# The class products of the first attention as 32x32 tiles

### What is the reference?

```python
emb_k = tab_vk[idx_v] + tab_hk[idx_h]      # by row distance and column distance
emb_v = tab_vv[idx_v] + tab_hv[idx_h]
attn = einsum('bhqd,bhkd->bhqk', q, k) * scale
attn = attn + einsum('bhqd,qkd->bhqk', q, emb_k) * scale
attn = softmax(attn)
out = einsum('bhqk,bhkd->bhqd', attn, v)
out = out + einsum('bhqk,qkd->bhqd', attn, emb_v)
return out.reshape(B, N, C) @ w_proj + b_proj
```

### What does the change do?

Both class products take their weights straight from the loaded tables, in which each table stands once for each of the four quarters of the partitions. For each class there are four matmuls in place of one, from 32 partitions of tokens to the same 32 partitions of the bank. POOL no longer clears or fills the 128 x 128 matrices, and these have no memory any more. TensorE waits for the load of the key tables instead of for POOL's copies; the small copy into `va0` keeps a semaphore of its own.

```diff
--- before.py
+++ after.py
@@ -465,10 +465,9 @@
         xnT0 = early("xnT0", [EC, 2, NTW])
         base, QT0, KT0 = early("q0_scaled", [128, HG * NT]), early("QT0", [128, HG * NT]), early("KT0", [128, HG * NT])
         wide_q, wide_k = early("wq0_by_head", [EC, 2, HG, 128]), early("wk0_by_head", [EC, 2, HG, 128])
-        key_classes, value_classes = (early(f"{n}_classes", [128, CLASSES, 128]) for n in ("key", "value"))
         va0 = early("va0", [128, IMAGES, HEADS // 2, HP])
         wide_cleared, wide_ready = sem("qk0_weights_cleared"), sem("qk0_weights_by_head")
-        tables_spread, KEYS_SPREAD, ROWS_SPREAD, ALL_SPREAD = sem("class_tables_spread"), 4, 5, 9
+        v0_classes = sem("v0_position_rows")
         UT0, OT0 = early("UT0", [128, HG, NT]), early("OT0", [128, HG, NT])
         pads0, pads1 = sem("pads0_cleared"), sem("pads1_cleared")
         q0_done, k0_done, v0_done = sem("q0_product"), sem("k0_product"), sem("v0_product")
@@ -661,17 +660,21 @@
                                     w[:, a, odd * EC:(odd + 1) * EC], start=a == 0, stop=a == 1)
                     last.then_inc(done, 1)
 
-                def by_classes(matrices, src, bank, done):
-
-                    for n, (cols, to) in enumerate(zip(position_classes(src), position_classes(head_columns(bank)))):
-                        last = nc.tensor.matmul(to, matrices[:, n, :], cols, start=n == 0, stop=n == CLASSES - 1,
-                                                skip_group_check=True)
+                def by_classes(tables, src, bank, done):
+
+                    quads = [slice(HP * j, HP * (j + 1)) for j in range(4)]
+                    cols = [position_classes(src[q, :]) for q in quads]
+                    to = [position_classes(head_columns(bank)[q, :]) for q in quads]
+                    for n in range(CLASSES):
+                        for j, q in enumerate(quads):
+                            last = nc.tensor.matmul(to[j][n], tables[q, n, :], cols[j][n], start=n == 0,
+                                                    stop=n == CLASSES - 1, skip_group_check=True)
                     last.then_inc(done, 1)
 
 
-                pe.wait_ge(tables_spread, KEYS_SPREAD)
+                await_pack(pe, "keys0")
                 pe.wait_ge(base_ready, 1)
-                by_classes(key_classes, base[:, :], 6, q0_classed)
+                by_classes(held["key_tables"], base[:, :], 6, q0_classed)
                 stay_warm(3, 7)
                 pe.wait_ge(k0_ready, 1)
                 pe.wait_ge(q0_ready, 2)
@@ -684,14 +687,13 @@
                     attn0.turn(pe, p)
                     stay_warm(2, attn0.sums_bank(p))
                     pe.wait_ge(v0_ready, 1)
-                    pe.wait_ge(tables_spread, ROWS_SPREAD)
+                    pe.wait_ge(v0_classes, 1)
                     attn0.weighted_sums(pe, p)
                     stay_warm((4, 2)[p], (0, 5)[p])
                 await_pack(pe, "sums0")
                 for p in range(GROUPS):
                     attn0.await_sums(pe, p)
-                pe.wait_ge(tables_spread, ALL_SPREAD)
-                by_classes(value_classes, UT0[:, :, :].rearrange("p g t -> p (g t)"), 0, o0_classed)
+                by_classes(held["value_tables"], UT0[:, :, :].rearrange("p g t -> p (g t)"), 0, o0_classed)
 
                 def project_out(p, w, src, done):
                     for g in range(HG):
@@ -1268,25 +1270,15 @@
                 attn0.gpsimd(pool)
                 nc.gpsimd.memset(w_sums[:, :], 0.0).then_inc(sums_cleared, 1)
                 nc.gpsimd.memset(all_ones[:, :], 1.0).then_inc(sums_cleared, 1)
-                for matrices in (key_classes, value_classes):
-                    nc.gpsimd.memset(matrices[:, :, :], 0.0).then_inc(sums_cleared, 1)
 
                 await_pack(pool, "qkv0")
                 pool.wait_ge(wide_cleared, 2)
                 nc.gpsimd.tensor_copy(heads_of(wide_k), compact(held["wk0"])).then_inc(wide_ready, 1)
                 pool.wait_ge(wide_ready, 2)
 
-                def by_head_blocks(matrices, tables, through):
-                    for j in range(4):
-                        rows = slice(HP * j, HP * (j + 1))
-                        nc.gpsimd.tensor_copy(matrices[rows, :, rows], tables[rows, :, :]).then_inc(tables_spread, 1)
-                    pool.wait_ge(tables_spread, through)
-
                 await_pack(pool, "keys0")
-                pool.wait_ge(sums_cleared, 4)
-                by_head_blocks(key_classes, held["key_tables"], KEYS_SPREAD)
                 nc.gpsimd.tensor_copy(va0[:, :, :, HD:HP].rearrange("k b h x -> k (b h) x"),
-                                      spread(held["v_rows"][:, :], 1, IMAGES * HEADS // 2)).then_inc(tables_spread, 1)
+                                      spread(held["v_rows"][:, :], 1, IMAGES * HEADS // 2)).then_inc(v0_classes, 1)
 
                 def add_bias(dst, src, ready, bias, done):
                     pool.wait_ge(ready, GROUPS)
@@ -1301,7 +1293,6 @@
 
 
                 await_pack(pool, "sums0")
-                by_head_blocks(value_classes, held["value_tables"], ALL_SPREAD)
                 add_bias(hb0, h0, h0_ready, held["bp0"][:, :], hb0_ready)
```

### What did one profiled run look like?

The page is one execution under the profiler, slowest core; times in us unless marked ns, Lnnn a source line. Parts: engine busy times, 40 slices in busy tenths (PEclk is TensorE's granted clock), DMA queues, the critical chain, the costliest instruction groups (busy, mean ns, idle before and its releaser), DMA issues.

```text
span 118.0 us, 3369 instructions; the slowest of 8 cores (116.9 to 118.0 us)
## 1 busy us (share of the span) xinstructions
PE 98.4 (83%) x1455; PEld 66.5 (56%) x1469; DVE 68.8 (58%) x176; ACT 56.7 (48%) x106; POOL 34.3 (29%) x52
## 2 busy tenths in 40 slices
PE   6819699987799999889999799977999668999931
PEld 1507299754496465567866556643957246544321
DVE  5002602476403719899974978747227975776981
ACT  5000510635306238978747999264063234758620
POOL 8501388000000006605000000003999995003000
PEclk9999999999999999999999999999999999999997
DMA  3998153637336293760000000000000000000001
GB/s 71 217 253 314 40 186 103 258 108 253 111 94 267 67 387 160 266 254 6 0 6 6 3 0 6 0 0 0 8 0 6 0 0 6 0 0 3 0 0 38
DMA packets 2487, 10.31 MB, mean 87 GB/s; under 512 B 536, under 2 KB 1064, under 8 KB 1832
## 3 DMA queue, kind: packets, MB, share of 16 engines
q1 hardware_dynamic: 2472, 10.09, 25.6%
HBM read 9.98 MB, written 0.11 MB: 86 GB/s over the span
## 4 chain that ended last, share of the span: by engine, by line
PE 53%; DVE 22%; ACT 12%; DMA 6%; issue 4%; SPq 1%; DVEq 0%
PE banks L740 8%; PE banks L570 6%; DMA x_and_tok_w<-in_emb_dram 6%; PE banks L788 6%; PE banks L667 6%; PE banks L698 4%; ACT hidden L967 3%; PE banks L650 3%; PE banks L850 3%; PE banks L225 3%; PE banks L752 3%; DVE a_probs L297 2%; DVE a_row_sum L285 2%; ACT a_probs L276 2%; PE banks L633 2%
## 5 line engine op out<-in xcount | busy, mean ns | idle before, releaser
L570 PE MATMUL banks<-zeros 128*128 128x512 bf16 x112 | 29.7, 390 | 3.2 <-issue 1.6
L1117 DVE TENSOR_TENSOR hidden<-hidden,weights_by_expert 128x864 f32<-128x864 f32 (+1 forms) x22 | 21.4, 1029 | 3.8 <-ACT hidden L967 3.7
L967 ACT ACTIVATE hidden<-banks 128x864 f32<-128x864 f32 (+1 forms) x22 | 18.0, 865 | 4.2 <-PE banks L740 4.0
L570 PEld LDWEIGHTS banks<-zeros 128*128 128x128 bf16 x126 | 11.3, 100 | 12.8 <-issue 1.5
L740 PE MATMUL banks<-z_by_head,w_by_row 17*128 17x144 f32 x256 | 11.2, 300 | 1.4 <-ACT hidden L967 1.4
L1329 POOL TENSOR_SCALAR pack_ffn_f<-pack_ffn_f,w_inverse 128x192 f32<-128x192 f32 (+1 forms) x6 | 4.2, 720 | 26.7 <-DVE ln_xn L113 26.7
L579 ACT ACT_TABLE_LOAD x9 | 11.5, 1283 | 0.9 <-PEq L1525 0.7
L740 PEld LDWEIGHTS banks<-z_by_head,w_by_row 17*128 17x128 f32 x256 | 8.6, 184 | 4.6 <-ACT hidden L967 3.8
L788 PE MATMUL banks<-hidden,pack_w_f 128*16 128x144 f32 x256 | 9.9, 288 | 0.0
L1311 POOL TENSOR_TENSOR expert_exp<-expert_scores,best 128x320 f32<-128x320 f32 x2 | 1.5, 730 | 25.0 <-ACT expert_scores L947 24.8
L788 PEld LDWEIGHTS banks<-hidden,pack_w_f 128*16 128x16 f32 x256 | 6.3, 96 | 2.7 <-issue 1.3
(11 more groups left out here) (177 smaller groups left out, 171.1 us busy)
## 6 DMA issues: line engine op xcount, KB each, us to landing
w_by_row<-in_w_dram SPq DMA_DIRECT2D x2, 1024.0 KB, 6.0
pack_ffn_f<-in_pack_ffn_f_dram SPq DMA_DIRECT2D x1, 1760.0 KB, 7.7
pack_attention_f<-in_pack_attention_f_dram SPq DMA_DIRECT2D x1, 1452.5 KB, 6.3
pack_w_f<-in_pack_w_f_dram SPq DMA_DIRECT2D x1, 1024.0 KB, 6.4
pack_qkv_f<-in_pack_qkv_f_dram SPq DMA_DIRECT2D x1, 594.0 KB, 8.3
pack_sums_f<-in_pack_sums_f_dram SPq DMA_DIRECT2D x1, 592.0 KB, 9.7
pack_choice_f<-in_pack_choice_f_dram SPq DMA_DIRECT2D x1, 512.0 KB, 3.6
x_and_tok_w<-in_emb_dram SPq DMA_DIRECT2D x1, 504.0 KB, 7.3
```

Of the source, the lines that this page charges most:

```text
L570: nc.tensor.matmul(ps[:, bank, :], zeros[:, 0:128], zeros[:, :], start=True, stop=True)
L967: nc.scalar.activation(hidden[:, at:at + width].rearrange("p (b n) -> p b n", b=banks), ps[:, bank:bank + banks, 0:run], ACT.Gelu_apprx_ta ...
L1117: nc.vector.tensor_tensor(own, own, weights, ALU.mult).then_inc(mult_done, 1)
```

### What were the times without the change?

| | |
|---|---|
| time, median of 3 runs | 120.5 us (120.36 to 122.66) |
| profiled execution, its own time | 119.79 us |
| its span, slowest core | 118.0 us |
| TensorE matmul busy | 98.4 us (83%) |
| VectorE, ScalarE, POOL busy | 68.8, 56.7, 34.3 us |
| granted TensorE clock, mean of cores | 0.985 to 0.996 |

### What did the forecast say?

TensorE's products were taken to set the pace: 3.20 - 1.8 = 1.4 us and 3.44 - 1.8 = 1.6 us saved, 3.0 together, taken as 2.8 after small losses: 120.5 - 2.8 = 117.7 us, range 116.6 to 119.2.

### What happened to the run time?

Slower: a run takes 1.9% more time than it did.

The kernel after takes 123.06 us (median of 4 runs, 122.51 to 124.37) against 120.69 us before: slower by 1.9%, ratio 1.019 with an interval of 1.0131 to 1.025. I had forecast 117.7 us. (Some executions of either kernel are disturbed and raise a median; the ratios here leave them out.)

What follows compares the result with a forecast made beforehand.

Steps and rivals of the forecast that it cites:

- Tiles run side by side: Class products: four quadrants work at once, and the new tiles write column groups of one bank without being serialised.
- the feared case: Class products: diagonal tiles accumulating in one bank do not overlap, 48 ns per record, 5.0 us each product, kernel 123.9 us.
- The 128 x 128 weights, not the columns, set the pace of the old product: Old class products: records take 123 and 132 ns for 60 or 84 columns because of their weights' size.
- 15 to 20 ns a record, 3.0 us saved in both products: Class products: 104 records take 1.55 to 2.1 us; 1.4 us saved in the first, 1.6 us in the second.
- POOL's copies are worth nothing by themselves: Around the class products: TensorE does not wait for POOL, so removing 4.2 us of copies and two memsets gains nothing.
- A little may be lost to issue: Class products: issue and ordering among the tiles cost a little, so 2.8 us is taken in place of 3.0.
- The clock stays: Whole kernel: unwritten assumption that the granted clock does not change; no size given.
- The kernel gets what a core gets: Whole kernel: unwritten assumption that the saving on one core's chain is the kernel's saving; 2.8 us taken off 120.5 us.

### Why was the prediction wrong?

The main cause: TensorE ran out of instructions. Each class product went from 26 to 104 matmul records, with as many weight loads, and they pass in 2.42 us. Together with the scores behind them they use up a block of 256 instructions in 3.85 us, faster than the next one is fetched while weights load. On the slowest core TensorE stood 2.02 us in the first scores and 1.83 us in the second product, and ran at half clock from 25.0 to 28.4 us. Shown by moving the boundary between two blocks: with 20 empty matmuls put in at the start, where TensorE waits anyway, and the products unchanged, the kernel took 118.51 us, ratio 0.9861 to before, where the change as made has 1.019. Of its two executions that were traced one has no stall over 0.3 us on any core, the other two of 0.5 us, each exactly 20 matmul records earlier than before.

Point by point:

- *Tiles run side by side.* Right. A record fell from 123 ns to 2.42 / 104 = 23 ns, and the feared case, tiles that do not overlap at 48 ns each, did not occur.
- *The 128 x 128 weights, not the columns, set the pace of the old product.* Not so. I read the mean of 123 ns against the 132 ns of a q or k record with 144 columns, and did not part the shapes: the old records with 60 columns took 108 ns and those with 84 took 155 ns, 1.8 ns a column in both. With tiles, four records of 84 columns take 148 ns together and save next to nothing; four of 60 columns take 54 ns, and nearly all of the gain is theirs: (14 x 108 - 56 x 13.6) ns = 0.75 us of the 0.78 us in the first product.
- *15 to 20 ns a record, 3.0 us saved in both products.* Mis-sized. The 12 ns of a score record with 36 columns, scaled to the mean of 65.5 columns, are 22 ns, above the range that I took. At 23 ns the products take 2.42 and, without a stall, 2.54 us; they save 0.78 + 0.90 = 1.68 us. Cores without a stall bear this out, 115.3 to 116.4 us with 20 empty matmuls at the start, against 116.9 to 118.0 before. So even with the stalls gone the ratio was 0.9861, where I had forecast 117.7 / 120.5 = 0.977.
- *POOL's copies are worth nothing by themselves.* Right: POOL lost 8.0 us of work, and the first product starts right behind the k product in both traces.
- *A little may be lost to issue.* This is the step that failed. I allowed 0.2 us; it was 3.85 us on the slowest core, and 0.5 us or more on seven of eight. The scores' 12 ns a record, from which I took the pace, show that TensorE can be fed so fast for 48 records; I never counted how many came in a row: the 256 instructions ahead of the first stall, 79 matmul records of the product and 49 behind it with their weight loads, pass in 3.85 us (17.25 to 21.10 us on the slowest core), and there TensorE could go on only 23.12 - 17.25 = 5.87 us after they began.
- *The clock stays.* I had taken this for granted. Between 17 and 40 us the granted clock fell to half on two cores of the kernel after, on three with 40 empty matmuls at the start, on three with the weight loads held back, and on none with 20 empty matmuls. All eight falls came behind a stall of 1.15 us or more; four stalls of 1.30 to 1.83 us passed without one.
- *The kernel gets what a core gets.* Also unspoken and wrong. Five of eight cores took 115.4 to 117.5 us, inside or under the old range, but the time is that of the slowest, and the length of the stall varies from none to 2.02 us among the cores.

That the weight loads delay the fetch was shown by holding them back: with 2% of DMA in use while the block was fetched, it had landed 1.84 to 2.49 us after the start of the product, not 2.72 to 4.96, and no core stalled in the first scores. What in them delays it is open, as on three of the stalled cores the DMA share was 0.00 for 1.5 us or more just before the packet started. That the number of instructions alone does it was refuted: the old kernel with 78 tiny matmuls more did not stall, since with the slow matmuls ahead of them TensorE came to the boundary 6.9 us after the start of the product, not 4.2. Open too is whether a stall lowers the clock by its idle time alone: in that kernel it fell on six cores with no stall. And two cores of the kernel after had been at half clock for 3.4 us ahead of the changed code, which no run explains.

### What carries over to other kernels?

When one large matmul is split into many small ones, count the instructions as well as the columns: find in the timeline the stretches where 128 matmul records with their loads pass quickly (3.85 us ahead of the first stall here, 5.2 us ahead of the second; with 40 empty matmuls two cores stalled even behind 5.8 us), and look for "issue" gaps at a fixed record while weights load. If one turns up, each empty matmul in an idle stretch ahead moves it, and every later one, by a record; where that ends well has to be tried: 20 took the loss away, 40 put it elsewhere. And before the cost of a record is scaled, part the records by shape: a mean of 23 ns stood here for 13.6 and 37. On several cores, judge such a change by its slowest core.

### What did the runs show of the hardware that was not expected?

- A stall for want of instructions ended 1.24 to 1.58 us after the packet had landed, in all runs and on all cores with one of 0.45 us or more, and the packet itself took 0.88 us at least and 2.05 at most.
- Of 32 x 32 float32 tiles on the diagonal, a record with 60 columns takes 13.6 ns and one with 84 columns, whose elements do not lie side by side, 37 ns; the scores, with 36 columns, take 12 ns. With 128 x 128 matrices the first two took 108 and 155 ns.
- 78 matmuls of 32 x 32 zeros in a row, on one tile, take 2.11 us, 27 ns each, and TensorE was granted half clock on six of eight cores, from 0.6 us before their end to 0.9 us after it, for up to 10.1 us.
